# Last attention's weighted sum with tokens on partitions, a count column, one merged load and a new order

**Profile.** How to read it: one execution, slowest core, us unless ns; L and a number is a source line. 1 busy time by engine, 2 the same in 40 slices (tenths; PEclk the granted TensorE clock), 3 DMA queues, 4 the chain that set the end, 5 groups by cost and what they waited for, 6 DMA issues and landing times.

```text
span 120.0 us, 3001 instructions; the slowest of 8 cores (117.4 to 120.0 us)
## 1 busy us (share of the span) xinstructions
PE 107.2 (89%) x1127; PEld 83.8 (70%) x1127; DVE 86.5 (72%) x266; ACT 60.7 (51%) x153; POOL 33.6 (28%) x52
## 2 busy tenths in 40 slices
PE   6759999995999999996998999999999999999930
PEld 4447977784766886474665775759999988989830
DVE  0335598668789996889999988589974647275882
ACT  1525076529859277412925951835873634605500
POOL 1130268648360062315503237300000200001211
PEclk9975555999999999999999999999999999999999
DMA  1699795000000000000000000000000000000101
GB/s 50 157 297 334 192 307 210 25 0 0 5 0 5 5 0 0 0 0 0 5 0 0 0 11 0 0 5 0 0 0 0 5 0 0 0 5 3 31 16 44
DMA packets 3551, 5.14 MB, mean 43 GB/s; under 512 B 1224, under 2 KB 2896, under 8 KB 3280
## 3 DMA queue, kind: packets, MB, share of 16 engines
q1 hardware_dynamic: 2832, 4.42, 12.2%
q10 hardware_dynamic: 704, 0.52, 1.7%
HBM read 4.68 MB, written 0.26 MB: 41 GB/s over the span
## 4 chain that ended last, share of the span: by engine, by line
PE 40%; issue 28%; POOL 15%; DVE 11%; ACT 3%; POOLq 1%; DVEq 0%
PE ps L908 36%; POOL rstd L250 4%; PE ps L915 2%; POOL wraw L234 2%; ACT PT L341 2%; PE ps L1197 1%; DVE src L593 1%; POOL bkf L309 1%; DVE wraw L647 1%; DVE wraw L649 1%; DVE wax L636 1%; POOL mv L242 1%; POOL keep L299 1%; DVE xn L593 1%; POOL hT L314 1%
## 5 line engine op out<-in xcount | busy, mean ns | idle before, releaser
L908 PE MATMUL ps<-zeros 128*128 128x256 bf16 x112 | 19.4, 317 | 1.1 <-POOL zeros L219 1.1
L341 ACT ACTIVATE PT<-ps,small 128x256 f32<-128x256 f32 x32 | 13.3, 467 | 11.1 <-PE ps L908 11.1
L908 PE MATMUL ps<-w_s,PT 128*128 128x128 f32 x128 | 16.5, 277 | 0.0
L908 PE MATMUL ps<-xmT,w_s 128*128 128x256 f32 x64 | 16.4, 384 | 0.0
L908 PEld LDWEIGHTS ps<-w_s,PT 128*128 128x128 f32 x128 | 15.8, 192 | 0.7 <-issue 0.2
L250 POOL TENSOR_TENSOR rstd<-mv,mhalf 128x2 f32<-128x2 f32 x10 | 7.4, 739 | 30.8 <-DVE mv L585 30.3
L908 PEld LDWEIGHTS ps<-zeros 128*128 128x128 bf16 x112 | 12.4, 115 | 4.5 <-POOL zeros L219 1.1
L908 PEld LDWEIGHTS ps<-xmT,w_s 128*128 128x128 f32 x64 | 11.1, 190 | 1.4 <-issue 0.4
L858 DVE SCALAR_TENSOR_TENSOR acc<-ps,wgt,acc 128x128 f32<-128x128 f32 x28 | 8.7, 343 | 2.8 <-PE ps L908 2.6
L257 POOL TENSOR_TENSOR rstd<-mv,mhalf 128x1 f32<-128x1 f32 x4 | 2.3, 572 | 21.2 <-DVE mv L878 21.2
L341 ACT ACTIVATE A<-ps 128x1024 f32<-128x1024 f32 x4 | 4.1, 1024 | 4.4 <-PE ps L908 4.4
(11 more groups left out here) (211 smaller groups left out, 236.4 us busy)
## 6 DMA issues: line engine op xcount, KB each, us to landing
w_s<-in_w SPq DMA_DIRECT2D x2, 1024.0 KB, 13.8
wraw<-in_ffn SPq DMA_DIRECT2D x1, 560.0 KB, 8.2
rows<-in_rows SPq DMA_DIRECT2D x1, 452.0 KB, 12.2
wdir<-in_wdir SPq DMA_DIRECT2D x1, 448.0 KB, 9.0
cT<-in_ctxT ACTq DMA_DIRECT2D x2, 128.0 KB, 4.9
out_dram<-res SPq DMA_DIRECT2D x4, 64.0 KB, 1.6
xin<-in_x SPq DMA_DIRECT2D x1, 128.0 KB, 3.7
w0T<-in_w ACTq DMA_DIRECT2D x1, 128.0 KB, 3.6
```

Of the source, the lines that this page charges most:

```text
L341: act.activation(dst, source, f, **kw).then_inc(done["ScalarE"][g], 1)
L908: return pe.matmul(o, l, r, start=start, stop=stop)
```

**Old kernel.**

| what | before |
|---|---|
| time, median of 3 (lowest to highest) | 122.39 us (122.26 to 122.64) |
| profiled execution: its own time, span of the slowest core | 121.8 us, 120.0 us |
| spans of the 8 cores | 117.4 to 120.0 us |
| TensorE busy (matmuls, weight loads) | 107.2 us, 83.8 us |
| VectorE busy | 86.5 us |
| ScalarE busy | 60.7 us |
| GpSimd busy | 33.6 us |
| filler matmuls | 112, 19.4 us busy |

**Computes.**

```python
# x, ctx_1024: 64 x 64 x 128; cores take 8 sequences each
x = x + tanh(g_xattn[0]) * _L0_xattn_ref(_layernorm(x), ctx, ctx, ...)    # a_ stages
x = x + tanh(g_ffn[0])   * _L0_ffn_ref(_layernorm(x), ...)                # f_ stages, FP4
x = x + tanh(g_xattn[1]) * _L1_xattn_ref(_layernorm(x), ctx, ctx, mask)   # c_ stages
x = x + tanh(g_ffn[1])   * _L1_ffn_ref(_layernorm(x), ...)                # s_, g_, e_ stages

# in _L1_ffn_ref: 16 heads of 8 features over 64 tokens
scores = einsum('bqhd,bkhd->bhqk', q, k) * HEAD_DIM ** -0.5
probs = softmax(scores, axis=-1)
out = einsum('bhqk,bkhd->bqhd', probs, v).reshape(B, T, d) @ Wo + bo
x = ln(src + out); ff = top-2 mixture of 8 experts(x); return ln(x + ff)
```

**Patch.** The weights of s_av are now the turned exponentials and the moving operand is V of two heads with a column of ones after each, so that a matmul yields for 64 query tokens 2 x 8 values and their two sums. s_r and s_n divide on the token partitions, and s_oT turns the result back. s_u, s_rx, s_rT and the old s_o go. ScalarE writes V into a buffer that GpSimd clears (cleared.3) and into which ScalarE writes the ones (counted). The small biases and gates come with the constants in one load, and the rows for the biases bo0 and bv1 in an earlier load of their own. Two of the normalisations (x1, x4) use another VectorE instruction. The lists of all engines but SyncE and the fillers (now 119) are rearranged; of the lists the diff below shows the places where the changed stages stand.

```diff
-        const = sb("const", [C_END])
+        const = sb("const", [C_END + S_END])
...
-        sm4 = sb("sm4", [G, T, HEADS]); rcx = sb("rcx", [G, T, P]); rc4 = sb("rc4", [G, N])
+        rc4 = sb("rc4", [G, T, HEADS]); vs = sb("vs", [G, TB, PAIRS, 2 * (HD + 1)]); o4 = xn0
...
-                sp.dma_start(small[:], small_in).then_inc(ld_small, 16)
                 sp.dma_start(const[:], consts).then_inc(ld_const, 16)
                 sp.dma_start(w0T[:, WV0:WO0 + 1], w0b).then_inc(ld_w0b, 16)
                 sp.dma_start(par[:], par_in).then_inc(ld_par, 16)
                 sp.dma_start(wraw[:], ffn).then_inc(ld_ffn, 16)
+                sp.dma_start(rows[:, 0:2 * P], wide(rows_in[0:2 * P])).then_inc(ld_bo, 16)
                 sp.dma_start(wdir[:], wdir_in).then_inc(ld_dir, 16)
                 sp.dma_start(msk[:].rearrange("p g t s -> p (g t) s"), m_v).then_inc(ld_m, 16)
-                sp.dma_start(rows[:], wide(rows_in)).then_inc(ld_rows, 16)
+                sp.dma_start(rows[:, 2 * P:R_END], wide(rows_in[2 * P:R_END])).then_inc(ld_rows, 16)
                 sp.dma_start(gw_s[:], gw).then_inc(ld_gate, 16)
                 sp.dma_start(b2_s[0:E], b2).then_inc(ld_b2, 16)
...
+                def counted(g, k):
+
+                    after(act, "GpSimd", "cleared", WEIGHTS, 3)
+                    half = slice(64 * k, 64 * k + 64)
+                    at = (HD + 1) * k + HD
+                    copy(g, vs[half, :, :, :, at:at + 1].rearrange("p g b r x -> p (g b) r x"),
+                         ones[half, 0:G * TB * PAIRS].rearrange("p (b r x) -> p b r x", r=PAIRS, x=1))
...
                 def s_v(g, h):
                     after(act, "TensorE", "s_v", g)
                     half = slice(64 * h, 64 * h + 64)
-                    copy(g, spread(vz[:, g], h), ps[g][half, 2 * BANK:2 * BANK + N]
-                         .rearrange("p (b c q d) -> p b c q d", b=TB, q=2, d=HD))
+                    after(act, "GpSimd", "cleared", WEIGHTS, 3)
+                    copy(g, vs[half, g, :, :, (HD + 1) * h:(HD + 1) * h + HD], ps[g][half, 2 * BANK:2 * BANK + N]
+                         .rearrange("p (b r d) -> p b r d", b=TB, d=HD))
...
-                def s_rx(g, k):
-                    after(act, "VectorE", "s_r", g)
-                    on_columns(g, rcx, sm4)
-
-                def s_rT(g, k):
-                    after(act, "TensorE", "s_rT", g)
-                    copy(g, rc4[:, g], bank(g, 1))
+                def s_oT(g, t):
+                    after(act, "TensorE", "s_oT", g, t)
+                    copy(g, oT4[:, g, P * t:P * t + P], bank(g, t, N, P))
...
-                            last = ve.tensor_scalar(dst[:, g, t, :], source(g, t), mv[:, i - 1, g, t, 0:1],
-                                                    rstd[:, i - 1, g, t:t + 1], ALU.subtract, ALU.mult)
+                            last = ve.scalar_tensor_tensor(out=dst[:, g, t, :], in0=source(g, t),
+                                                           scalar=mv[:, i - 1, g, t, 0:1],
+                                                           in1=rstd[:, i - 1, g, t:t + 1].to_broadcast([P, P]),
+                                                           op0=ALU.subtract, op1=ALU.mult)
...
-                def s_u(g, t):
-
-                    after(ve, "ScalarE", "s_e", g, t)
-                    end(g, ve.tensor_reduce(sm4[:, g, t].rearrange("p (y x j) -> p x y j", x=2, y=2),
-                                            P4[:, g, t].rearrange("p (x y j s) -> p x y j s", x=2, y=2, s=S),
-                                            AX.X, ALU.add))
-
-                def s_r(g, k):
-                    after(ve, "VectorE", "s_u", g, T - 1)
-                    end(g, ve.reciprocal(sm4[:, g], sm4[:, g]))
-
-                def s_o(g, k):
-                    after(ve, "TensorE", "s_av", g, T - 1)
-                    after(ve, "ScalarE", "s_rT", g)
-                    end(g, ve.tensor_tensor(oT4[:, g], bank(g, 0), rc4[:, g], ALU.mult))
+                def s_r(g, t):
+
+                    after(ve, "TensorE", "s_av", g, t)
+                    end(g, ve.reciprocal(rc4[:, g, t].rearrange("p (r h) -> p r h", h=2),
+                                         bank(g, t, 0, PAIRS * 2 * (HD + 1))
+                                         .rearrange("p (r x) -> p r x", r=PAIRS)[:, :, HD:2 * HD + 2:HD + 1]))
+
+                def s_n(g, t):
+                    after(ve, "VectorE", "s_r", g, t)
+                    end(g, ve.tensor_tensor(o4[:, g, t].rearrange("p (h d) -> p h d", d=HD),
+                                            bank(g, t, 0, PAIRS * 2 * (HD + 1))
+                                            .rearrange("p (h x) -> p h x", h=HEADS)[:, :, 0:HD],
+                                            rep(rc4[:, g, t], 2, HD), ALU.mult))
 
...
-                    for b in range(2):
-                        at = P * t + S * b
-                        for q in range(2):
-                            for c in range(Q4):
-                                pr = 2 * c + q
-                                last = mm(ps[g][32 * c:32 * c + 32, at:at + S], vz[:, g, Q4 * (2 * t + b) + c, q, :],
-                                          PT4[:, g, t, P * pr + S * b:P * pr + S * b + S], q == 0, q == 1)
-                    end(g, last)
-
-                def s_rT(g, k):
-                    after(pe, "ScalarE", "s_rx", g)
-
-                    after(pe, "ScalarE", "s_t", g, 0)
-                    turned(g, bank(g, 1), rcx)
+                        after(pe, "ScalarE", "counted", WEIGHTS, 1)
+                    wide = 2 * (HD + 1)
+                    for pr in range(PAIRS):
+                        for b in range(2):
+                            at = BANK * t + wide * pr
+                            last = mm(ps[g][64 * b:64 * b + 64, at:at + wide], PT4[:, g, t, P * pr + S * b:P * pr + S * b + S],
+                                      vs[:, g, 2 * t + b, pr, :])
+                    end(g, last)
+
+                def s_oT(g, t):
+                    after(pe, "VectorE", "s_n", g, t)
+                    end(g, pe.transpose(bank(g, t, N, P), o4[:, g, t], ident))
 
                 def s_b(g, k):
...
-                    after(pe, "VectorE", "s_o", g)
+                    after(pe, "ScalarE", "s_oT", g, 1)
                     back(g, bank(g, 2), oT4, wdir[:, FWO, :])
...
 ORDER = {
     "TensorE": """
-        a_k.0:0 a_xT.0:0 a_q.0:0 a_ssk.0:0 a_v.0:0 a_k.0:1 a_ssq.0:0 a_s.0:0 a_s.1:0 a_sh.0:0 a_sh.1:0
-        a_v.0:1 a_xT.0:1 a_av.0:0 a_rqT.0:0 c_k.0:0 a_q.0:1 a_av.1:0 c_v.0:0 a_r.0:0 a_o.0:0 a_ssq.0:1
...
-        s_sh.0:0 s_sh.1:0 f_dn.0:1 f_hT.1:1 f_dn.1:1 c_xT.0:1 c_s.0:1 s_t.0:0 s_t.1:0 c_pT.0:1 c_av.0:1
-        s_av.0:0 s_av.1:0 s_rT.0:0 s_b.0:0 s_o.0:0 s_xT.0:1 s_v.0:1 s_k.0:1 e_xT.0:0 s_q.0:1 g_b.0:0
-        g_l.0:0 e_h.0:0 e_h.3:0 e_h.1:0 s_s.1:1 s_s.0:1 s_sh.1:1 s_sh.0:1 e_h.2:0 g_t.0:0 e_h.5:0
...
+        a_k.0:0 a_xT.0:0 a_q.0:0 a_v.0:0 a_ssk.0:0 a_ssq.0:0 a_s.0:0 a_sh.0:0 a_s.1:0 a_v.0:1 a_sh.1:0
+        a_rqT.0:0 a_av.0:0 a_av.1:0 a_r.0:0 a_o.0:0 a_xT.0:1 c_k.0:0 a_k.0:1 a_q.0:1 c_v.0:0 c_m.0:0
+        a_ssq.0:1 w_t.0:2 w_t.1:2 w_t.2:2 f_xT.1:0 f_xT.0:0 a_ssk.0:1 f_gu.0:0 f_gu.1:0 a_s.0:1 a_sh.0:1
...
+        s_sh.0:0 s_sh.1:0 f_dn.0:1 f_hT.1:1 f_dn.1:1 c_xT.0:1 c_s.0:1 s_t.0:0 s_t.1:0 c_pT.0:1 s_av.0:0
+        c_av.0:1 s_av.1:0 s_oT.0:0 s_b.0:0 s_oT.1:0 s_o.0:0 s_xT.0:1 s_v.0:1 s_k.0:1 e_xT.0:0 s_q.0:1
+        g_b.0:0 g_l.0:0 e_h.0:0 e_h.2:0 e_h.1:0 s_s.0:1 s_s.1:1 s_sh.0:1 s_sh.1:1 e_h.3:0 g_t.0:0
...
-        n1.0:0 n1.1:0 n1.2:0 x1.0:0 a_q.0:0 a_q.1:0 n1.0:1 n1.1:1 a_rk.0:0 a_vb.0:0 n1.2:1 a_rq.0:0
-        w_q.0:2 w_q.1:2 w_q.2:2 w_q.3:2 a_rk.1:0 a_vz.0:0 a_rq.1:0 a_vz.1:0 x1.0:1 w_q.4:2 w_q.5:2
-        a_o.0:0 a_q.0:1 n2.0:0 n2.1:0 f_qx0.0:0 f_qx1.0:0 f_qx0.1:0 f_qx0.2:0 f_qx1.1:0 f_qx0.6:0
...
+        n1.0:0 n1.1:0 n1.2:0 x1.0:0 a_q.0:0 a_q.1:0 n1.0:1 a_vb.0:0 a_rk.0:0 a_rq.0:0 a_rq.1:0 w_q.0:2
+        w_q.1:2 w_q.2:2 w_q.3:2 a_rk.1:0 n1.1:1 a_vz.0:0 a_vz.1:0 n1.2:1 a_o.0:0 x1.0:1 w_q.4:2 w_q.5:2
+        n2.0:0 n2.1:0 a_vb.0:1 f_qx0.0:0 a_q.0:1 f_qx1.0:0 f_qx0.1:0 f_qx1.1:0 a_rq.0:1 f_qx1.2:0
...
+        n3.1:1 s_d.1:0 c_s.0:1 c_s.1:1 c_s.2:1 c_s.3:1 s_r.0:0 c_p.0:1 s_n.0:0 c_x.0:1 c_x.1:1 n4.0:1
+        s_r.1:0 n4.1:1 s_n.1:0 n4.2:1 x4.0:1 n5.0:0 n5.1:0 n5.2:0 x5.0:0 x5.1:0 x5.2:0 x5.3:0 s_k.0:1
...
-        r1.0:0 cleared.0:2 r1.0:1 cleared.1:2 w_q.0:2 mask.0:0 scaled.0:2 a_xb.0:0 mask.0:1 w_q.1:2
-        r2.0:0 r2.1:0 mask.1:0 cleared.2:2 mask.1:1 scaled.4:2 c_f.0:0 a_xb.0:1 scaled.3:2 scaled.1:2
...
+        cleared.0:2 cleared.1:2 cleared.2:2 cleared.3:2 r1.0:0 scaled.0:2 a_xb.0:0 w_q.0:2 r1.0:1
+        w_q.1:2 r2.0:0 mask.0:0 mask.1:0 r2.1:0 mask.0:1 scaled.1:2 a_xb.0:1 c_f.0:0 scaled.4:2 c_f.1:0
...
 IDLE = """
     a_k.0:0 17 0.0
-    a_q.0:0 4 0.1
-    a_xT.0:1 19 1.0
-    c_v.0:0 1 0.2
-    w_t.0:2 4 1.1
+    a_xT.0:0 4 0.0
+    a_q.0:0 9 0.1
+    a_s.0:0 5 0.0
+    a_sh.0:0 4 0.3
+    a_av.0:0 11 0.0
```

(111 more changed lines are left out.)

48 lines of the change are left out of this document (2 added, 46 removed).

**Predicted.** VectorE was taken as near its limit from about 12 to 66 us, TensorE as gapless from about 76 us. Terms -2.3 - 0.5 + 1.45 + 0.9 = -0.45 us, from 122.39 to 121.9 us; range 120.0 to 124.0 us.

**Outcome.** Slower: a run takes 2.8% more time than it did.

| | before | after |
|---|---|---|
| time, median (lowest to highest) | 122.41 us (122.26 to 122.64) | 126.94 us (124.92 to 128.04) |
| ratio after to before, 95% interval | | 1.0277 (1.0147 to 1.0408) |
| profiled execution: time, spans of the cores | 121.8 us, 117.4 to 120.0 us | 127.13 us, 118.5 to 125.3 us |
| TensorE, VectorE busy | 107.2 us, 86.5 us | 109.2 us, 82.6 us |

What follows compares the result with a forecast made beforehand.

Steps and rivals of the forecast that it cites:

- the early gain: First attention: group 0's values before group 1's transposes, 11 fillers; VectorE's second normalisation about 2.5 us sooner, counted -2.3 us.
- The wait for the FP4 weights: Strongest slower case: waiting for FP4 weights before the first gate product eats early savings; -0.9 + 2.35 gives about 123.8 us.
- The new instruction for x1 and x4: VectorE normalisation: x4 takes 0.61 instead of 0.99 us for two tiles, on the chain perhaps once or twice: -0.5 us.
- The late loss: Last attention's weighted sums, weights 64 wide: 2.56 us per group against 1.10; +1.45 us for group 1, +0.9 for group 0.
- The sums that VectorE no longer adds: Last attention: VectorE's dropped sums were not on the path, so their time buys nothing late.

**Why the prediction was wrong.**

**The main cause.** The time rose from 122.41 to 126.94 us because the early gain was lost to a stop of TensorE, while the way from the first FP4 gate product (the first matmul of the feed-forward) to the last matmul became 3.6 us longer on every core.

Ahead of the gate product the changed kernel is 2.5 us sooner when TensorE isn't stopped (part of that is the clock's, see below): with 2 MB of weight loads held back the gate product came at 29.3 us in the median core, against 31.8 us before. As the changed kernel stands it came at 31.4 us, and on the slowest core at 34.7 us against 33.0 us. TensorE stopped there for want of instructions on five of eight cores for 0.6 to 2.7 us, in the middle of the first attention's weighted matmuls, until 1.2 to 1.6 us after a 16 KB instruction packet that ran among the weight loads had ended. With the loads held back the packet began at 12.6 to 13.7 us instead of 14.1 to 19.0 us, the stop was gone on all cores, and the changed kernel took 124.2 us; the same hold did nothing to the kernel before (ratio 0.9997).

Behind the gate product every core takes 85.7 us to its last matmul where it took 82.1 us. With the old attention put back into the new order it was 83.8 us. So 1.9 us are the new attention's and 1.7 us the new order's (with the other instructions and loads that changed). On the profiled slowest core the sum closes: 1.7 us at the gate product and 3.6 us behind it are 5.3 us, the difference of the two profiled executions (127.13 and 121.8 us).

The times of all executions say the same, less sharply. Ratios to the kernel before (each in its own series):

| | loads as they were | 2 MB held back |
|---|---|---|
| new order, old attention | 1.0256 | 0.9941 |
| new order, new attention (the changed kernel) | 1.0277 | 1.0126 |

The hold is worth 3.2% (about 2.4 to 3.9%) with the old attention and 1.5% (about 0.1 to 2.9%) with the new. The new attention costs 1.9% (about 1.2 to 2.6%) with the loads held back, 2.3 us, which agrees with the traces; with the stop in both kernels it costs 0.2% with an interval of some 1.4% either way. The traces don't show that it is cheaper there (85.7 against 83.8 us again); what differs is how long TensorE stopped, and that scatters between executions. So the stop is shown, but its size in the changed kernel is known only roughly.

**The early gain (-2.3 us): the step that failed.** The prediction put the first attention's values ahead of group 1's transposes, dropped 8 of 19 fillers (matmuls on zeros), and counted VectorE's second normalisation 2.5 us sooner. It counted TensorE's instructions as always at hand. Without the stop the gain is there in about the forecast size (2.5 us at the gate product in the median core). What was missed is that the 19 fillers and the transposes also covered the time until TensorE's next instructions were in. The kernel's time is that of the slowest core: its second normalisation began at 25.5 us against 26.4 us before, but its first gate matmul at 34.7 against 33.0 us. The prediction read one core of the kernel before; the changed kernel's cores lie 6.8 us apart against 2.6 us.

That one core also misled in another way, which the prediction had no term for. Its 19 fillers took 3.92 us at the 1.2 GHz level; on a core at the 2.4 GHz level they took 2.25 us. The rows are core 0's fillers, then the stretch from 5 to 20 us of core 0 and of core 5, the slowest (us, busy us of each engine, granted clock, DMA share, GB/s), all before:

```profile
13.56 2.25 PE L908 MATMUL ps<-zeros 128*128 128x256 bf16 x19
...
5.00:20.00 15.00, 11.53 (x187) 8.86 (x187) 11.22 (x28) 8.53 (x21) 8.11 (x9) 0.98 0.92 271
...
5.00:20.00 15.00, 13.31 (x140) 10.36 (x141) 9.32 (x25) 7.13 (x16) 6.09 (x8) 0.58 0.88 266
```

In the changed kernel the granted clock over this stretch was 0.95 to 1.00 on all cores; before it was 0.58 to 0.66 on four. So that the gain came out near the forecast is in part luck: how much of it is the order's and how much the clock's was not separated.

**The wait for the FP4 weights** was named as the strongest way to the slower side, at 123.8 us. The measured time lies beyond it and beyond the range of 120.0 to 124.0 us. In the new order GpSimd's last product of the weights begins 0.2 us behind the second normalisation on every core, where it began 2.2 to 3.4 us ahead of it before, and the way from that normalisation to the gate product is 7.2 to 7.9 us instead of 6.6 us. So what was forecast costs at most 0.6 to 1.3 us; VectorE's work beside that product lies in the same stretch (a tensor-scalar of 0.35 us took 1.00 us there), and the two were not separated. On the slowest core the product began at 25.67 us instead of 23.14 us, because VectorE stood still behind the stopped TensorE. On the three cores with the longest stops the clock fell to the 1.2 GHz level for 3.4 to 6.8 us, during the stop or up to 1.6 us after it, and the same way took 8.3 to 9.4 us. Moving the weights' steps ahead of the waiting stage made it worse, 128.67 us: they began 4 us sooner in the median core (17.0 instead of 20.9 us), but VectorE's next stage took 2.34 instead of 0.60 us beside GpSimd's product, TensorE waited for it, TensorE's clock fell on all cores (0.62 to 0.81 over 20 to 29 us), and the first gate matmul came later still. How the stop's loss is shared between the lower clock and the held lists was not separated.

**The new instruction for x1 and x4 (-0.5 us)** got its number, 0.61 us for two tiles instead of 0.99 us, but not for the reason given. The old instruction (tensor-scalar) took 0.99 us or 1.00 us for two tiles only beside a GpSimd memset or product, and 0.60 us beside a GpSimd tensor-scalar. Rows of core 5, before:

```profile
6.13 0.95 POOL L227 MEMSET vz<- 128x1024 f32 x1
6.22 1.00 DVE L593 TENSOR_SCALAR xn<-xin,mv,rstd 128x128 f32<-128x128 f32 x2 [0.81 <-POOL rstd L250]
...
19.02 0.62 POOL L272 TENSOR_SCALAR bo_s<-rows,tg 128x128 f32<-128x128 f32 x1
19.15 0.60 DVE L593 TENSOR_SCALAR xn<-xin,mv,rstd 128x128 f32<-128x128 f32 x2
...
72.22 0.72 POOL L320 TENSOR_TENSOR xb<-xs,ln2b_s 128x256 f32<-128x256 f32 x1
72.29 0.99 DVE L593 TENSOR_SCALAR src<-xs,mv,rstd 128x128 f32<-128x128 f32 x2
```

One tile with GpSimd idle took 0.33 us with the old instruction and 0.35 us with the new. The change also rearranged GpSimd's list, and no GpSimd instruction ran beside x1 or x4 on any core; so the shorter time is put down to GpSimd's place and not to the instruction. The two were not changed one at a time.

**The late loss (+2.35 us)** is 1.9 us by the traces, 1.5 us of it behind group 1's masked scores. The estimate for the weighted matmuls was too high: a group took 2.05 us against 1.10 us, so +0.95 us and not +1.45 us, as it was taken from matmuls of 0.040 us an instruction and these took 0.032 us. The rest is the chain behind them: reciprocal, product, turning back and copy for each tile. With the loads held back, the way from group 1's masked scores to group 0's xm (the expert layers' input) is 10.3 us with the new attention and 9.5 us with the old, and from group 1's weighted values to its xm 7.2 us against 6.5 us. In the old order, where VectorE's reciprocal for group 0 holds up group 1's finished result, the new attention costs 3.3 us by the traces, and it alone took 126.62 us.

**The sums that VectorE no longer adds** (4.7 us of work in four reductions) were said to buy nothing late. So it was: VectorE's busy time fell from 86.5 to 82.6 us and the late stretch grew.

**The new order behind the gate product** had no term: the prediction's terms there, -0.5 + 2.35, come to +1.85 us where the traces show +3.6 us. The new order costs 1.7 us of it: with the old attention 0.7 us from the gate product to group 1's masked scores (33.8 against 33.1 us) and 1.0 us from there to the last matmul (50.06 against 49.02 us). This takes most of the 2.5 us that it gains ahead of the gate product; 0.6% of the time as measured (121.61 us) is what is left.
